# Cross-attention with the values stationary in four column tiles, and softmax sums by a product with ones

**Profiler page.** One profiled execution on the slowest core, in us unless ns is written; L12 is line 12 of the kernel. 1 busy time (PEld: TensorE's weight loads), 2 busy tenths in 40 slices (PEclk: granted clock), 3 DMA queues, 4 the chain that ended last, 5 costly groups with the idle time before them and its releaser, 6 DMA issues. The chain is left out here.

```text
span 1487.2 us, 41615 instructions
## 1 busy us (share of the span) xinstructions
PE 1399.9 (94%) x15754; PEld 1181.9 (79%) x15754; DVE 860.5 (58%) x2005; ACT 778.8 (52%) x1560; POOL 500.8 (34%) x550
## 2 busy tenths in 40 slices
PE   6789999999999999999999999999999899984796
PEld 3378888888888888888888888888878677764696
DVE  7756555655655565556456555655555356655764
ACT  2345555655555565555555555555555433333653
POOL 3333333333333333333333333333323121111455
PEclk9999999999999999999999999999999999995999
DMA  7042110210111121102101101211010100004886
GB/s 253 19 158 77 31 30 16 91 31 16 62 46 30 30 78 30 30 16 92 30 16 62 48 28 30 78 30 31 17 74 2 60 3 30 30 30 178 220 182 140
DMA packets 38937, 91.24 MB, mean 61 GB/s; under 512 B 8135, under 2 KB 11722, under 8 KB 37258
## 3 DMA queue, kind: packets, MB, share of 16 engines
q1 hardware_dynamic: 31904, 72.38, 14.5%
q0 software_dynamic: 6432, 16.32, 4.8%
q10 hardware_dynamic: 434, 0.08, 0.0%
HBM read 71.93 MB, written 36.01 MB: 73 GB/s over the span
## 5 line engine op out<-in xcount | busy, mean ns | idle before, releaser
L1088 POOL TENSOR_TENSOR ksq<-kc 128x512 f32<-128x512 f32 x200 | 208.4, 1042 | 423.8 <-DVE kc L1133 421.9
L1133 DVE TENSOR_TENSOR kc<-psum,bk_sb 128x512 f32<-128x512 f32 x200 | 138.3, 692 | 235.2 <-PE psum L107 234.7
L990 ACT COPY v_sb<-psum 128x512 f32<-128x512 f32 x192 | 112.7, 587 | 277.2 <-PE psum L107 277.2
L1004 ACT ACTIVATE probs<-psum 128x1024 f32<-128x1024 f32 x208 | 201.0, 1023 | 76.6 <-PE psum L1279 76.5
L1081 POOL TENSOR_TENSOR y_lo<-y_sb,y_hi 128x256 fp32r<-128x256 f32 x190 | 139.8, 736 | 231.4 <-ACT y_hi L963 231.3
L1279 PE MATMUL psum<-qbd,k 64*128 64x128 f32 x3328 | 211.9, 278 | 0.1
L1296 PEld LDWEIGHTS psum<-v_sb,probs 128*64 128x64 f32 x6144 | 187.4, 138 | 18.5 <-issue 18.5
L1139 DVE TENSOR_REDUCE kss<-ksq 128x16 f32<-128x512 f32 x200 | 136.5, 682 | 111.4 <-POOL ksq L1088 111.4
L1296 PE MATMUL psum<-v_sb,probs 128*64 128x33 f32 x6144 | 198.1, 224 | 0.0
L1279 PEld LDWEIGHTS psum<-qbd,k 64*128 64x128 f32 x3328 | 193.3, 188 | 4.5 <-ACT k L976 0.3
L107 PE MATMUL psum<-wk_hi,y_hi 128*128 128x512 f32 x400 | 176.8, 442 | 10.7 <-issue 8.6
(11 more groups left out here) (272 smaller groups left out, 1983.9 us busy)
## 6 DMA issues: line engine op xcount, KB each, us to landing
y_sb<-in_y SPq DMA_DIRECT2D x48, 512.0 KB, 3.6
slots_dram<-in_blank SPq DMA_DIRECT2D x9, 2080.0 KB
expert_raw<-in_experts SPq DMA_DIRECT2D x8, 1024.0 KB, 6.9
x_sb<-slots_dram SPq DMA_DIRECT2D x23, 260.0 KB, 3.2
x_sb<-in_x SPq DMA_DIRECT2D x1, 1536.0 KB, 10.7
wq<-in_wq SPq DMA_DIRECT2D x4, 256.0 KB, 4.4
xa_wo<-in_wo SPq DMA_DIRECT2D x1, 1024.0 KB, 12.1
y_tail<-in_y_tail SPq DMA_DIRECT2D x8, 128.0 KB, 21.2
```

Source lines behind the costliest of these rows:

```text
L1004: nc.scalar.activation(probs[:, buf(u), :], psum[:, bank:bank + 2, :].rearrange("p a n -> p (a n)"), ACT.Exp, scale=SCALE).then_inc(s["ex" ...
L1088: nc.gpsimd.tensor_tensor(sq[:, buf(n)], kc[:, buf(n)], kc[:, buf(n)], ALU.mult).then_inc(s["ksq"], 1)
L1133: nc.vector.tensor_tensor(kc[:, buf(n)], psum[:, K_BANK, :], g.bk[:], ALU.add).then_inc(s["kb"], 1)
```

**Starting point.**

- median of 3 runs: 1487.69 us (1486.96 to 1585.24)
- span of the profiled execution: 1487.2 us
- TensorE busy: matmuls, weight loads: 1399.9 us (94%), 1181.9 us (79%)
- VectorE busy: 860.5 us (58%)
- ScalarE busy: 778.8 us (52%)
- GpSimd busy: 500.8 us (34%)
- weighted product, all chunks but the last of a half: 6144 records, 198.1 us, mean 224 ns
- scores: 3328 records, 211.9 us, mean 278 ns

**Task.**

```python
q = ln((layernorm(x) @ Wq + bq).reshape(b, 64, 16, 32), qn_w, qn_b)
k = ln((y_main @ Wk + bk).reshape(b, 1585, 16, 32), kn_w, kn_b)
v = (y_main @ Wv + bv).reshape(b, 1585, 16, 32)
ctx = softmax(q @ k.T * SCALE) @ v                  # for each of the 16 heads
ctx_dca = softmax(q @ k_dca.T * SCALE) @ v_dca      # the 16 further rows
x = x + (ctx + ctx_dca) @ Wo + bo
```

**Change tried.** The value of a head (32 columns) becomes stationary, in the column tile of 32 output partitions that belongs to it, and the 64 columns of `probs` are the moving operand. The output is then transposed as `ctxT` needs it, and the turning of ctx by TensorE and its copy go. The column of ones goes as well: after the second chunk of a step VectorE adds the two tiles of `probs`, and TensorE multiplies that total by a tile of ones, in four column tiles of 256 moving columns; in the last chunk of a half `probs` itself is summed, once for each of the two softmaxes. The sums come out spread over the 32 partitions of a head, so that reciprocals are taken of 128x512 elements, in four parts.

```diff
                     for n in range(2 if tail(u) else 1):
-                        for p in range(PAIRS):
-                            for j in range(2):
-                                h = 2 * p + j
+                        bank = V_BANK if n else O_BANK
+                        for k in range(KD):
+                            for r in range(4):
+                                h = k // 2 * 8 + r * 2 + k % 2
                                 v = g.v_last[:, half, n, h, :] if tail(u) else g.v[:, (u - half) % VBUFS, h, :]
-                                last = pe.matmul(psum[j * SQ:(j + 1) * SQ, V_BANK if n else O_BANK, p * VW1:(p + 1) * VW1],
-                                                 probs[:, buf(u), place(h) * SQ:(place(h) + 1) * SQ], v,
-                                                 start=(p == 0 and (column(u) == 0 or n == 1)), stop=tail(u), skip_group_check=True)
+                                last = pe.matmul(psum[r * HD:(r + 1) * HD, bank, k * SQ:(k + 1) * SQ], v,
+                                                 probs[:, buf(u), place(h) * SQ:(place(h) + 1) * SQ],
+                                                 start=(k == 0 and (column(u) == 0 or n == 1)), stop=tail(u), skip_group_check=True)
+                    if tail(u):
+                        for n, bank in ((1, V_BANK), (0, O_BANK)):
+                            last = counts(bank, g.counted[:, half * 2 + n], probs[:, buf(u), :], n == 1)
+                    elif column(u) % 2:
+                        pe.wait_ge(s["pa"], added(i, u))
+                        last = counts(O_BANK, g.counted[:, 4], total[:], False)
                     last.then_inc(s["pv"], 1)
 
-                def turn_ctx(b):
...
+                def counts(bank, rows, src, stop):
+
+                    for r in range(4):
+                        last = pe.matmul(psum[r * HD:(r + 1) * HD, bank, KD * SQ:2 * KD * SQ], rows, heads_in(src, r),
+                                         start=False, stop=stop, skip_group_check=True)
+                    return last
...
+                def add(i, u):
+
+                    i, u = at(i, u, UNITS)
+                    dve.wait_ge(s["ex"], unit(i, u))
+                    dve.wait_ge(s["pv"], unit(i, u - 2))
+                    dve.wait_ge(s["pa"], added(i, u) - 1)
+                    nc.vector.tensor_tensor(total[:], probs[:, 0, :], probs[:, 1, :], ALU.add).then_inc(s["pa"], 1)
+
+                def invert(b, part):
+
+                    dve.wait_ge(s["oe"], b + 2)
+                    sums = o_sb[:, part // 2, 1, part % 2 * P:(part % 2 + 1) * P]
+                    nc.vector.reciprocal(sums, sums).then_inc(s["rc"], 1)
...
                     for j, n in enumerate(ns):
                         k_bias(i, n)
+                        between()
                         if j:
                             k_norm(i, ns[j - 1])
                         k_reduce(i, n)
...
-            for n, dst in enumerate((g.ctx, od)):
-                engine.tensor_tensor(dst[:], o_sb[:, n, :, 0:HD], spread(rinv[:, n], HD), ALU.mult).then_inc(s["onp"], 1)
-            wait.wait_ge(s["onp"], b * 2 + 2)
-            engine.tensor_tensor(g.ctx[:], g.ctx[:], od[:], ALU.add).then_inc(s["on"], 1)
+            for n in range(2):
+                engine.tensor_tensor(o_sb[:, n, 0], o_sb[:, n, 0], o_sb[:, n, 1], ALU.mult).then_inc(s["onp"], 1)
+            wait.wait_ge(s["onp"], b * 2 + 4)
+            engine.tensor_tensor(g.ctxT[:, :, :, bass.ds(b * SQ + SQ, SQ)], by_rows(o_sb[:, 0, 0]), by_rows(o_sb[:, 1, 0]),
+                                 ALU.add).then_inc(s["on"], 1)
```

More of the change, by code:

```diff
@@ L36 @@
 GROUPS = H // 4
-VW1 = HD + 1
 VBUFS = 6
@@ L165, in prepare @@
         yd = sb("yd", [P, KC, B * DCA])
-        bq = g.o_sb[:].rearrange("p a q n -> p (a q n)")[:, 0:D]
+        bq = g.o_sb[:, 0].rearrange("p q n -> p (q n)")
         bkd = g.kc[:, 2]
@@ L323, in _ @@
                 nc.gpsimd.memset(g.k32[:, 2:4], 0.0)
-                nc.gpsimd.memset(g.v[:], 1.0)
-                nc.gpsimd.memset(g.ctx[:], 0.0)
+                nc.gpsimd.memset(g.counted[:, 4], 1.0)
+                nc.gpsimd.memset(g.o_sb[:, 1], 1.0)
+                nc.gpsimd.memset(g.counted[:, 0:4], 0.0)
                 nc.gpsimd.memset(g.v_last[:], 0.0).then_inc(s["zero"], 1)
@@ L330, in _ @@
                 for n, col in enumerate((6, 7, 10, 11)):
-                    nc.gpsimd.tensor_tensor(g.v_last[:, n // 2, n % 2, :, HD], g.v_last[:, n // 2, n % 2, :, HD],
-                                            g.cols[:, col:col + 1].to_broadcast([P, H]), ALU.add)
+                    nc.gpsimd.tensor_tensor(g.counted[:, n], g.counted[:, n],
+                                            g.cols[:, col:col + 1].to_broadcast([P, HD]), ALU.add)
                 square(0, 0)
@@ L754, in cross_attention @@
         s = Sems(nc, ctx, "xa")
-        kc, o_sb, rinv, od = g.kc, g.o_sb, g.rinv, g.od
+        kc, o_sb = g.kc, g.o_sb
         sq = sb("ksq", [P, 3, D])
@@ L764, in cross_attention @@
         probs = sb("probs", [P, 3, H * SQ])
+        total = sb("total", [P, H * SQ])
         select = sb("select", [2, 3, P])
@@ L813, in last_unit, with added @@
             return u - UNITS + CH if u == TAIL else u - CH if u == UNITS - 1 else u - 2 if column(u) >= 2 else u - 3
+        ADDS = LAST // 2
+        def added(i, u):
+            i, u = at(i, u, UNITS)
+            half = u // CH
+            return i * (2 * ADDS) + (2 * ADDS + half * ADDS + (u - half * CH) // 2 + 1)
         def same_tail(u):
@@ L866, in units, with by_rows, heads_in @@
             return [turn * UNITS + u for u in GROUP[group]]
+        def by_rows(ap):
+            return ap.rearrange("p (g j q) -> p g j q", g=2, j=2)
+        def heads_in(ap, r):
+            return ap.rearrange("p (a g b n) -> p a g b n", a=2, g=2, b=2)[:, r % 2, :, r // 2, :]
         def normalise(b, wait, engine):
-            for n, dst in enumerate((g.ctx, od)):
-                engine.tensor_tensor(dst[:], o_sb[:, n, :, 0:HD], spread(rinv[:, n], HD), ALU.mult).then_inc(s["onp"], 1)
-            wait.wait_ge(s["onp"], b * 2 + 2)
-            engine.tensor_tensor(g.ctx[:], g.ctx[:], od[:], ALU.add).then_inc(s["on"], 1)
+            for n in range(2):
[3 more added lines that the diff above has]
+                                 ALU.add).then_inc(s["on"], 1)
         with nc.Block() as block:
@@ L950, in _ @@
                 act.sem_inc(s["oe"], 1)
-                act.sem_inc(s["ce"], 1)
                 def y_high(i, n):
@@ L1002, in exps @@
                     act.wait_ge(s["pv"], unit(i, last_unit(u)))
+                    if not tail(u):
+                        act.wait_ge(s["pa"], added(i, last_unit(u)))
                     bank = S_PLACES[j]
@@ L1010, in o_evac @@
                     act.wait_ge(s["on"], b + 1)
[L1011 to L1019, removed]
+                    for n, bank in ((1, V_BANK), (0, O_BANK)):
+                        last = nc.scalar.copy(o_sb[:, n], psum[:, bank, :].rearrange("p (a n) -> p a n", a=2))
+                    last.then_inc(s["oe"], 1)
                 def first(guarded):
@@ L1047, in steps @@
                             first_seed(0)
-                        if group in (1, 7):
-                            ctx_evac(i * 2 + group // 6)
                         project, turned, high = (projections(group + n, room) for n in (2, 1, 3))
@@ L1072, in _ @@
                 pool.sem_inc(s["ylo"], PROJ + EARLY)
-                pool.sem_inc(s["on"], 1)
                 def y_low(i, n):
@@ L1111, in steps @@
                     for group in range(1, GR + 1 if room else GR):
-                        if group in (6, 12):
+                        if group in (3, 9):
                             b = i * 2 + (group // 6 - 1)
-                            pool.wait_ge(s["rc"], b + 1)
-                            pool.wait_ge(s["ct"], b + 1)
+                            pool.wait_ge(s["rc"], b * 4 + 8)
                             normalise(b, pool, nc.gpsimd)
@@ L1127, in _ @@
                     dve.sem_inc(s[stage], PROJ)
+                dve.sem_inc(s["pa"], 2 * ADDS)
+                dve.sem_inc(s["rc"], 2)
                 def k_bias(i, n):
@@ L1166, in second_keys, with chunks, between @@
                                           g.kd[:, :, bass.ds(i * (2 * DCA) + half * DCA, DCA)]).then_inc(s["kd"], 1)
-                def chunks(i, ns):
+                def add(i, u):
+                    i, u = at(i, u, UNITS)
+                    dve.wait_ge(s["ex"], unit(i, u))
[6 more added lines that the diff above has]
+                    nc.vector.reciprocal(sums, sums).then_inc(s["rc"], 1)
+                def chunks(i, ns, us=(), b=None, parts=()):
+                    us, parts = list(us), list(parts)
+                    def between():
+                        if us:
+                            add(i, us.pop(0))
+                        elif parts:
+                            invert(b, parts.pop(0))
```

(50 more changed lines are left out.)

**Outcome.** Run time went down by 3.6%.

| | before | after |
|---|---|---|
| median | 1490.8 us (4 runs, 1486.96 to 1585.24) | 1436.51 us (4 runs, 1436.29 to 1437.58) |
| ratio to before, 95% interval | | 0.9642 [0.9612, 0.9673] |
| span of the profiled execution | 1487.2 us | 1434.8 us |
| weighted product: records, time from start to start | 7168, 29.4 ns | 7168, 14.4 ns |
| sums by ones | none | 128, of 0.43 us when more column-tile work follows |

The kernel is 3.6% faster, some 53 us. One of the four runs before (1585.24 us) was slow and is left out of the ratio; the kernels of the experiments that ran once show a granted clock of 0.973 to 0.978, like the fast runs (0.969 to 0.977). A record is one entry of TensorE in the trace, and a matmul of the program shows as two of them: the four of a sum make eight records.

The account below looks back on a forecast made before the run. TensorE was taken to bound the cross-attention: 107 us gained on the weighted product less 60 us for the new sums by ones gives 47 us net, so 1440 us, between 1420 and 1485.

Parts of the forecast that it names:

- TensorE alone sets the time: Cross-attention: TensorE, busy 898 of 900 us at full clock, bounds it, if the other engines keep up.
- 14.5 ns a record: Weighted product: four tiles side by side start a record every 14.5 ns instead of 29.4; 104 us, a gain of 107.
- the 58 ns that were put down: Weighted product: about 58 ns for four records, from half the columns of the self-attention's score product, four per 110 ns.
- 60 us for the sums: New sums by ones on TensorE: 0.45 to 0.5 us for each of 128 sums, 60 us added.
- VectorE's addition of two chunks is hidden: VectorE's sum over 128x1024: about 1.3 us each, some 125 us in 96 steps, below TensorE's time; little key-chain delay.
- The way to a slower kernel: Weighted product: four 128-row tiles start no faster than two, 29.4 ns stay, sums add 60 us; about 1545 us; slower chance 0.17.

**Why the prediction was right.**

The measured time was 1436.5 us, the forecast 1440 us. The main cause is that the records of the weighted product start every 14.4 ns instead of every 29.4 ns, since four column tiles of 32 columns work side by side where two of 64 did: 7168 records give 107.5 us back. The softmax sums by ones take about half of that, and 53 us remain.

- **TensorE alone sets the time.** Forecast from a stretch in which it was busy for 898 of 900 us. It held: after the change it is busy for 897.86 of the same 900 us. With 96 sums by ones more on TensorE, or 96 fewer, the time moved by 42 us up and 40 us down.
- **14.5 ns a record, from the self-attention's four-tile product.** It was 14.4 ns. That the tile count is the cause, and not the smaller load, was shown by putting all heads into one column tile (56.2 ns a record, 1735.5 us) and into two (28.4 ns, 1535.6 us). With two tiles the swapped operands are as slow as the old ones (29.4 ns) within 1 ns, so the swap pays because with 32 stationary columns four tiles are at work. Two points of the forecast were not worked out. The self-attention's product of queries and keys starts four records of 128 columns in 110 ns, and half of that is 55 ns, not the 58 ns that were put down; 57.5 ns were measured. And its four tiles are quarters of 64 rows by 64 columns: that column tiles with all 128 rows would run side by side like them stood in no row before, and was rightly named as the main risk.
- **60 us for the sums.** They cost 55 us: 0.42 to 0.44 us each by the kernels with 96 more and 96 fewer, times 128. The forecast of 0.45 to 0.5 us was a little high, and the turning of ctx, which TensorE no longer does, was left out: two records at the end of a half, 0.19 us from their start to the next product (719.21 to 719.40 us before), some 3 us in all. Both make the forecast too slow, by some 8 us together; the sum with the measured terms is 107.5 + 3 - 55 = 55.5 us, less 2 us that are lost behind the cross-attention (below), against the 53 us measured and 47 us forecast.
- **VectorE's addition of two chunks is hidden.** It is: 1.22 us each, 117 us in all. With it undone, so that TensorE sums each chunk itself, the kernel took 1478.4 us; with the sums of the steps left out on both engines, 1396.5 us. The changed kernel lies midway, as TensorE's sums alone make it. The addition takes the sums of the steps from 192 to 96 and is worth 42 us. That it slows GpSimd's squares of the keys beside it, from 1042 to 1430 ns on average, was not foreseen, and no delay of the end shows from it.
- **The way to a slower kernel**, four tiles with their own moving data that start no faster than two, about 1545 us, did not come about. Its price was well judged: with two tiles at work the kernel takes 1535.6 us.

Some 2 us are given back behind the cross-attention. From the last weighted or summed record to the end of the execution there were 307.8 us before (1179.44 to 1487.2) and 309.8 us after (1124.99 to 1434.8). One of them is the first query product of the self-attention, 4.05 us from start to next start before and 5.09 us after; the granted clock was 0.88 on average over it before and 0.69 after, a mix of full and half clock, not long after TensorE had stood idle for 4.85 and 4.88 us. Why it was lower after the change was not tried.

The Trainium skill's page "TensorEngine Tiling (Array Packing)", section "Key Properties", says that different tiles can run weight loads and matmuls in parallel; the 56.2, 28.4 and 14.4 ns with one, two and four tiles agree. Its page "TensorE: Matmul & The Clock Gate", section "Wait — 56ns, not 53.3ns?", gives about 25 ns as the least time from start to start; by it the weighted product would have gained only 7168 x 4.4 = 32 us, an estimate, and the kernel would have been slower for its sums. Across column tiles the trace shows 14.4 ns, so here that floor does not hold.

**What to carry to other kernels.**

When a matmul's two free sizes are small, count how many tiles of the array work at once: make the operand of 32 columns stationary and deal neighbouring matmuls to different column tiles. The order matters: with the four heads of a tile one behind the other the same work took 147 us more, and with heads from two tiles in turn, then from the other two, 29 us more. Price the sums that a column of ones used to give for free before swapping, and let an engine with time to spare add tiles first: one VectorE addition for every two chunks halved the sums of the steps on TensorE, worth 42 us.

**What the runs showed of the hardware that was not expected.**

TensorE's records are not strictly in order across column tiles. With all heads of the weighted product in the first tile, three records of the sums start from 672.71 us on, ahead of the last weighted record, which is before them in the program:

```profile
672.71 0.42 PE L1349 MATMUL psum<-total,counted 128*32 128x256 f32 x3
672.76 0.22 PE L1335 MATMUL psum<-probs,v_sb 128*32 128x64 f32 x1
```

The page "TensorE: Matmul & The Clock Gate" of the Trainium skill, section "Part 3: Packing small matmuls — row/col tiling", calls matmuls strictly first in, first out in start and end; these starts differ from that. The number of records that go ahead is that of the tiles without weighted work: three here, and two in the kernel with heads in two tiles (670.84 us, ahead of weighted records at 670.88 us). That each goes to one of those tiles is a reading of these counts; the rows do not name the tile.

VectorE's addition slows GpSimd. Timeline of the kernel after, at a step's addition:

```profile
681.21 1.22 DVE L1184 TENSOR_TENSOR total<-probs 128x1024 f32<-128x1024 f32 x1
681.37 1.95 POOL L1097 TENSOR_TENSOR ksq<-kc 128x512 f32<-128x512 f32 x1 [5.62 <-DVE kc L1143]
```

The square that falls beside the addition takes 1.95 us instead of 1.04. Of the 200 squares, the 86 that overlap an addition take 1.94 us on average and the other 114 take 1.04; the mean of all is 1430 ns where it was 1042, and with the addition undone it is 1040 ns again. VectorE's addition is not seen to be slowed: 1.22 us on average, and 1.23 us in the two places without work of GpSimd beside it. The Trainium skill's "GPSIMD Engine Reference", section "Key points", says that the two engines share SBUF interfaces and contend when VectorE reads two SBUF inputs; the addition does, and the trace agrees. Here no loss of time shows. The program transposes the keys of a group only in the next one, which leaves them time; that this is the reason was not tried.
